# Layer 0 of a graph network on one core: another order of ScalarE's odd mixing slots

### Which function is being tuned?

```python
h = logmap0(proj(x, c), c)
h = batchnorm(conv1d(h, w_qkv, pad=2))             # 256 -> 768 channels
qkv = proj(expmap0(relu(h), c), c)
s = conv1d(conv1d(logmap0(qkv), w_dw), w_pw)        # by channel, then in groups
t2 = logmap0(proj(expmap0(concat([t, s])))) 
out = vk_q(relu(q), relu(k), v) / (sum(v) + 1e-15)
ft = conv1d(logmap0(proj(expmap0(out, c), c), c), w_res) + b_res
fx = proj(expmap0(ft, c), c)
...
x = x + gnn(xn, edge_index) + mix(xn)
x = x + ffn(layernorm(x))
```

### Which lines change?

In ScalarE's odd slots the order was: two roots (L996, L1000), relu (L1006), turned outputs' copy (L1013), residual products' copy (L1019), square (L1022). It is now: residual products' copy, relu, turned outputs' copy, two roots, turned rows' copy, square. The turned rows' copy (L965), with the load of the rows of two tiles later that follows it, was the first of the even slot (two slots old); it now acts on tiles one slot old, in the odd slot. The waits of each step are the same as before. TensorE and VectorE are unchanged.

```diff
@@ ScalarE's mix_slot, layer 0 @@
-                    t = at_slot(i, 2)
+                    t = at_slot(i, 8)
...
+                    t = at_slot(i, 11)
+                    if t is not None:
+                        act.wait_ge(s("ft_made"), g(t) + 1)
+                        if t >= 2:
+                            act.wait_ge(s(f"mix_stored{t % 2}"), 16 * parity_count(t - 2))
+                        act.activation(ft[:, t % 2, :], ps[0:PT, 6, D:2 * D], ACT.Copy).then_inc(s("ft_out"), 1)
+                    t = at_slot(i, 3)
+                    if t is not None:
+                        act.wait_ge(s("qkv_made"), g(t) + 1)
+                        if g(t) >= 3:
+                            act.wait_ge(s("o_ready"), g(t) - 2)
+                        ao.link(act.activation(cat[:, t % 3, 0:CH3].rearrange("p (a b) -> p a b", a=2), ps[0:PT, 0:2, 0:CH3 // 2], ACT.Relu))
+                        act.sem_inc(s("relu_done"), 1)
+                    t = at_slot(i, 9)
+                    if t is not None:
+                        act.wait_ge(s("o_turned"), g(t) + 1)
...
+                        act.activation(oT_ring[...], ps[:, 2, 0:4 * PT]..., ACT.Copy).then_inc(s("oT_ready"), 1)
+                    t = at_slot(i, 7)
+                    if t is not None:
+                        act.wait_ge(s("norms2_clipped"), g(t) + 1)
+                        act.activation(c(t, 5, 2), c(t, 5, 2), ACT.Sqrt).then_inc(s("norms_ready"), 1)
+                    t = at_slot(i, 9)
+                    if t is not None:
+                        act.wait_ge(s("on2_clipped"), g(t) + 1)
+                        act.activation(c(t, 15), c(t, 15), ACT.Sqrt).then_inc(s("on_ready"), 1)
+                    t = at_slot(i, 1)
                     if t is not None:
                         act.wait_ge(s("hin_turned"), g(t) + 1)
                         if g(t) >= 2:
                             act.wait_ge(s("qkv_made"), g(t) - 1)
                         act.activation(hT_ring[...], ps[:, 6, 0:2 * PT]..., ACT.Copy).then_inc(s("hT_ready"), 1)
                         if t + 2 < NM:
                             load_rows(t + 2)
...
-                    t = at_slot(i, 7)
...
-                    t = at_slot(i, 9)
...
-                    t = at_slot(i, 3)
...
-                    t = at_slot(i, 9)
...
-                    t = at_slot(i, 11)
...
                     t = at_slot(i, 3)
                     if t is not None:
                         ao.link(act.activation(junk[:, 0:CH3], cat[:, t % 3, 0:CH3], ACT.Square, accum_out=c(t, 0)))
```

More of the change, by code:

```diff
@@ L991, in mix_slot @@
                         act.dma_start(mix_d[:, g(t), :], ft[:, t % 2, :]).then_inc(s(f"mix_stored{t % 2}"), 16)
-                    t = at_slot(i, 7)
+                    t = at_slot(i, 11)
                     if t is not None:
-                        act.wait_ge(s("norms2_clipped"), g(t) + 1)
-                        act.activation(c(t, 5, 2), c(t, 5, 2), ACT.Sqrt).then_inc(s("norms_ready"), 1)
-                    t = at_slot(i, 9)
-                    if t is not None:
-                        act.wait_ge(s("on2_clipped"), g(t) + 1)
-                        act.activation(c(t, 15), c(t, 15), ACT.Sqrt).then_inc(s("on_ready"), 1)
+                        act.wait_ge(s("ft_made"), g(t) + 1)
+                        if t >= 2:
+                            act.wait_ge(s(f"mix_stored{t % 2}"), 16 * parity_count(t - 2))
+                        act.activation(ft[:, t % 2, :], ps[0:PT, 6, D:2 * D], ACT.Copy).then_inc(s("ft_out"), 1)
                     t = at_slot(i, 3)
@@ L1013, in mix_slot @@
                         act.activation(oT_ring[:, 4 * (t % 2):4 * (t % 2) + 4, :], ps[:, 2, 0:4 * PT].rearrange("p (k c) -> p k c", k=4), ACT.Copy).then_inc(s("oT_ready"), 1)
-                    t = at_slot(i, 11)
+                    t = at_slot(i, 7)
                     if t is not None:
[L1016 to L1019, removed]
+                        act.wait_ge(s("norms2_clipped"), g(t) + 1)
[6 more added lines that the diff above has]
+                    if t is not None:
+                        act.wait_ge(s("hin_turned"), g(t) + 1)
+                        if g(t) >= 2:
+                            act.wait_ge(s("qkv_made"), g(t) - 1)
+                        act.activation(hT_ring[:, 2 * (t % 2):2 * (t % 2) + 2, :], ps[:, 6, 0:2 * PT].rearrange("p (k c) -> p k c", k=2), ACT.Copy).then_inc(s("hT_ready"), 1)
+                        if t + 2 < NM:
+                            load_rows(t + 2)
                     t = at_slot(i, 3)
```

### What does the profiler show before the change?

One profiled execution on the slowest core, in us unless ns is written; L12 is line 12 of the kernel. 1 busy time (PEld: TensorE's weight loads), 2 busy tenths in 40 slices (PEclk: granted clock), 3 DMA queues, 4 the chain that ended last, 5 costly groups with the idle time before them and its releaser, 6 DMA issues.

```text
span 3123.4 us, 35503 instructions
## 1 busy us (share of the span) xinstructions
PE 2205.8 (71%) x8926; PEld 1604.7 (51%) x8926; DVE 1539.7 (49%) x3687; ACT 1586.5 (51%) x3866; POOL 1536.8 (49%) x1617
## 2 busy tenths in 40 slices
PE   2785668887887877877434567667776666668799
PEld 1563446665665655655323444445544444445558
DVE  8899736665666565655462123323332333334432
ACT  6411357775776756666442444444544445455520
POOL 2000466664665555556635665546655555556300
PEclk9897689997999988988766878888887878889889
DMA  7300233332333333333433333333333333333242
GB/s 187 107 25 17 77 95 100 103 103 79 108 108 96 101 92 94 97 91 97 130 109 90 101 108 91 100 91 101 110 98 90 92 96 93 101 94 112 81 105 75
DMA packets 145156, 300.23 MB, mean 96 GB/s; under 512 B 31588, under 2 KB 89618, under 8 KB 143087
## 3 DMA queue, kind: packets, MB, share of 16 engines
q0 software_dynamic: 75264, 205.62, 22.7%
q10 hardware_dynamic: 52000, 51.21, 5.4%
q1 hardware_dynamic: 17698, 41.13, 4.8%
HBM read 259.44 MB, written 38.40 MB: 95 GB/s over the span
## 4 chain that ended last, share of the span: by engine, by line
PE 29%; DVE 21%; another core or an unknown queue 20%; ACT 16%; issue 11%; ACTq 2%; DVEq 1%; DMA 1%; SPq 0%
PE ps L1443 12%; ACT arena_b L944 5%; ACT whole L946 3%; PE ps L1677 3%; DVE arena_a L1760 3%; PE ps L1576 3%; DVE arena_a L1761 2%; PE ps L1462 2%; DVE whole L2072 2%; PE ps L1581 2%; DVE whole L2126 1%; ACT arena_b L935 1%; PE ps L1560 1%; PE ps L1479 1%
## 5 line engine op out<-in xcount | busy, mean ns | idle before, releaser
L808 POOL DMA_INDIRECT whole<-table,arena_a x1568 | 1517.7, 968 | 1167.5 <-issue 439.1
L1443 PE MATMUL ps<-whole 128*125 x3968 | 1059.5, 419 | 288.4 <-issue 190.1
L1443 PEld LDWEIGHTS ps<-whole 128*125 128x125 f32 x3968 | 811.0, 209 | 490.1 <-issue 355.0
L2072 DVE TENSOR_TENSOR whole<-ps,whole 125x257 f32 (+1 forms) x496 | 210.2, 424 | 1236.2 <-remote 664.5
L944 ACT ACTIVATE arena_b<-iota_row,arena_a 128x125 f32<-128x125 f32 (+1 forms) x1496 | 459.0, 387 | 101.8 <-issue 60.3
L946 ACT ACTIVATE whole<-arena_b,ones 128x1000 f32<-128x1000 f32 (+1 forms) x248 | 279.8, 1128 | 8.8 <-ACT arena_b L944 0.7
L1462 PE MATMUL ps<-arena_b,whole 128*125 128x384 f32 x400 | 183.4, 587 | 0.0
L935 ACT ACTIVATE arena_b<-iota_row,arena_a 128x125 bf16<-128x125 f32 x488 | 153.6, 388 | 37.8 <-issue 32.2
L2126 DVE RECIPROCAL whole<-whole 125x512 f32<-125x512 f32 x50 | 167.7, 3353 | 2.8 <-DVE whole L2125 1.1
L1581 PE MATMUL ps<-arena_b,whole 125*128 125x257 f32 x400 | 106.7, 415 | 30.2 <-DVE whole L2275 29.5
L1576 PE MATMUL ps<-arena_b 128*125 128x512 f32 x200 | 127.7, 771 | 0.0
(11 more groups left out here) (436 smaller groups left out, 3145.8 us busy)
## 6 DMA issues: line engine op xcount, KB each, us to landing
whole<-table,arena_a POOLq DMA_INDIRECT x1568
arena_a<-table ACTq DMA_DIRECT2D x100, 125.0 KB
whole<-xn_rows ACTq DMA_DIRECT2D x50, 125.0 KB
mix_rows<-whole ACTq DMA_DIRECT2D x50, 125.0 KB
table<-whole ACTq DMA_DIRECT2D x50, 125.0 KB
arena_b<-in_x_dram ACTq DMA_DIRECT2D x50, 125.0 KB
arena_b<-mix_rows ACTq DMA_DIRECT2D x50, 125.0 KB
x_rows<-whole ACTq DMA_DIRECT2D x50, 125.0 KB
```

Of the source, the lines that this page charges most:

```text
L808: pool.indirect_dma_start(gat[:, GRP * slot + k, 0:D], None, table[l], bass.IndirectOffsetOnAxis(ap=s_dst[:, n:n + 1], axis=0)).then_inc(s ...
L1443: mm = pe.matmul(ps[0:PT, banks[at % len(banks)], 0:width], onehot[:, ROUND * (r % 2) + QS * k + n, :], gat[:, bass.ds(slots[QS * k + n], ...
L2072: dve.tensor_tensor(to, ps[0:PT, banks[at % len(banks)], 0:width].unsqueeze(1), to, ALU.add).then_inc(s("agg_added"), 1)
```

### What were the times without the change?

| | |
|---|---|
| time, median of 3 | 3138.98 us (3135.52 to 3139.51) |
| profiled execution, its own time | 3125.24 us |
| its span | 3123.4 us |
| PE busy | 2205.8 us (71%) |
| ACT busy | 1586.5 us (51%) |
| DVE busy | 1539.7 us (49%) |
| POOL busy | 1536.8 us (49%) |

### What did the forecast say?

ScalarE and TensorE were taken to form a loop in the mixing slots. 49 tiles times 1.3 us of waiting, 64 us, half counted as 32, less 6, gave 26 us more: 3165 us, 8 in 10 between 3122 and 3212 us.

### What happened to the run time?

The kernel now needs 1.3% more time.

| | before | after |
|---|---|---|
| median | 3135.59 us (20 runs) | 3174.2 us (20 runs) |
| lowest and highest | 3106.41 to 3164.28 us | 3141.21 to 3202.77 us |
| ratio, 95% interval | 1 | 1.0128 (1.0103 to 1.0153) |
| span of the profiled execution | 3123.4 us | 3191.6 us |

The ratio of 1.0128 is 40 us of 3135.59 us, 32 to 48 us by its interval; the medians are 38.6 us apart.

A forecast was written before the change was run, and what follows sets the result against it.

The forecast's parts named there:

- the wait of the turned rows' copy: ScalarE's odd slot: copy waits about 1.3 us for transposes behind 16 sum matmuls, against at most 0.6 to 0.9 us before.
- The sum: Mix branch: 49 tiles times 1.3 us is 64 us, half counted, 32 us, less 6 us: 26 us more, 3165 us.
- let half of it count: Mix tiles: average about 22 us against 16 tight, long waits hide delay, so 32 of 64 us were counted.
- The roots' delay: ScalarE's odd slot: roots about 1.8 us later, delaying VectorE's odd chain and its output for the next even slot.
- The gain of 6 us for banks freed earlier: Even slot: without the 0.38 us rows' copy ahead, ScalarE frees the products' banks earlier for TensorE; 6 us taken off.
- The residual products' copy going first: Head of ScalarE's odd slot: said to help TensorE little, as it is busy with sums until the transposes of L1490.

### Why was the prediction right, and where its steps were off?

The change put ScalarE's residual products' copy first in the odd slot, the roots behind relu and outputs' copy, and the turned rows' copy into the odd slot, a half earlier. The forecast was 3165 us, slower; measured were 3174.2 us, a ratio of 1.0128 (1.0103 to 1.0153).

**The main cause is the wait of the turned rows' copy.** The forecast said that its source is not ready in the odd slot, as TensorE turns the rows behind 16 sum matmuls, and that square, one-hot rows and the next even slot stand behind that wait. The runs show it outright. With this copy alone moved the kernel took 3174.7 us, ratio 1.0157 (1.0099 to 1.0216), and ScalarE's idle ahead of the copy went from 34.4 to 134.0 us. With nothing moved but a bare wait for the turned rows put ahead of the square it took 3152.04 us where the kernel before, run beside it, took 3120.52 us: 31.5 us between the medians, ratio 1.0182 (1.0094 to 1.027).

**Its size** came out near by two errors that met. The sum took 1.3 us for the wait of a tile, 49 times, 64 us, as if the copy had not waited before (it had, 0.7 us a tile), and let half of it count, 32 us. With the copy alone moved it waited 2.7 us a tile, 2.0 us or in all 100 us more than before, and the medians moved by 41 us: the wait was larger than the forecast's, and less than half of it was passed on. With the bare wait the medians moved by 32 us for 134 us of waiting ahead of the square, of which 17 us were saved ahead of the rows' copy. In the change itself the copy's idle grew by 60 us, to 94.3 us, and the medians moved by 39 us, but there the residual copy, now first, takes part of the waiting. That half would count was a guess and not worked out; which of the long waits elsewhere hide the rest was not tried apart.

**TensorE's clock** was not in the sum. With the change TensorE waited longer ahead of its products, and behind such a wait the granted clock was 0.50, the level of 1.2 GHz, where it had been 1.00: four products of 384 columns took 2.92 us after 3.88 us of idle, and in a slot of the kernel before 1.55 us after 1.18 us of idle. For the same 3577 matmuls TensorE was busy for 830.3 us in the mix stretch and not 801.5 us. With the roots put first in the change it was 832.2 us, with the rows' copy alone moved 811.1 us, and with the bare wait 805.0 us. As that last run lost its time with 3.5 us more of TensorE's work, the clock adds to the loss but is not its main cause.

**The roots' delay** was forecast as a second loss, VectorE's odd chain starting late. VectorE did wait, over 230 us where it had waited 13.2 us. But with the roots put first and all else as in the change, that wait fell to 18.5 us and the ratio stayed at 1.0151 (1.0106 to 1.0195): in the change the wait was slack. The likely reason is that VectorE's result is wanted by ScalarE in the next even slot, and ScalarE was late itself by the rows' copy. With that copy back in the even slot the picture is another. With the roots behind relu and outputs' copy the kernel took 3146.59 us, ratio 1.0083 (1.0047 to 1.0119), and with the roots ahead of them 3122.55 us, ratio 1.0006 (0.9965 to 1.0047); nothing else differs between the two, and their means are 18 us apart with a standard error of 5 us. So late roots cost some 20 us when the larger wait is away, and nothing measurable beside it: the costs do not add up.

**The gain of 6 us for banks freed earlier** was the step that failed. TensorE's idle ahead of the products, which wait for ScalarE's copy of the earlier products, went from 114.9 to 144.4 us. It was 161.2 us with the bare wait, where the rows' copy stayed in the even slot, and 129.8 us with that copy moved and the same wait: taking the copy out of the even slot does shorten this idle, but the later start of the slot lengthens it by more, and the times of the two runs (ratios 1.0182 and 1.0157) show no gain. 6 us is less than these intervals can resolve.

**The residual products' copy going first** was said to help little. Moved alone, it took 147 us more of ScalarE's idle onto itself (35.5 to 182.7 us), among others from the relu (68.1 us before), and the ratio was 1.0006 (0.9965 to 1.0047).

The Trainium skill, Perfetto Trace Analysis, section "Identifying the Most-Contended Engine", advises to find the engine with the highest occupancy and to work on that first, and to judge TensorE by its share of the peak rate and by the busy share of its weight loads, not by that of its matmuls. The trace agrees as far as busy shares go: of the 800 us from 500 to 1300 us before, ScalarE was busy for 541 us, VectorE for 497 us, GpSimd for 484 us and TensorE's weight loads for 473 us (its matmuls for 641 us), and it was a wait put into ScalarE's queue that lengthened the kernel.

### What carries over to other kernels?

A step moved earlier in an in-order queue takes its wait along, and everything behind it pays: before moving it, look up on the producer's queue when its source is made and what stands ahead of that. The amount of idle time after a change does not name its cause: here taking some 215 us of VectorE's idle away gave nothing back, while 100 us more of idle ahead of one copy on ScalarE cost about 40 us. A wait that costs nothing beside a larger one can cost when that is gone: late roots cost nothing measurable in the change and some 20 us without the rows' move. A longer wait of TensorE can also lower its granted clock for the matmuls behind it, so compare its busy time for the same matmuls. A bare wait, put in without moving anything, is a clean test of such a cause.

### What did the runs show beside it?

ScalarE stands at times for about 10 us though what it waits for seems to be there. In the timeline of after, where L990, the residual products' copy, needs the products of L1479:

```profile
539.78 1.89 PE L1479 MATMUL ps<-arena_b,whole 128*125 128x256 f32 x8
...
541.51 3.63 PE L1443 MATMUL ps<-whole 128*125 x16
...
549.20 0.39 ACT L990 ACTIVATE whole<-ps 125x256 f32<-125x256 f32 x1 [10.14 <-remote]
...
549.72 0.65 PE L1490 MATMUL ps<-ident,whole 125*128 125x125 f32 x2 [4.58 <-ACT whole L990]
```

By its row L1479 is through at 541.67 us, and L990 starts at 549.20 us. But the ends of matmuls in these rows are modelled. The trace also keeps when each semaphore was raised: that of L1479 at 549.17 us, and those of the two sums of L1443 behind it at 549.26 and 549.36 us. So ScalarE waited for TensorE's signal here, and "remote" stands for it. What held TensorE's signals back for 7.5 us is open.

One candidate is the fetch of instructions. The Trainium skill, Runtime: NRT & Kernel Launch, section "Instruction fetch mechanics", says that an engine's instructions are fetched in blocks of 16 KiB and that this is mostly hidden. The page of the profile counts 83 packets with 1.36 MB on one instruction queue and 111 with 0.91 MB on the other, so about 16 KB and 8 KB each, with the change and without. Between 539.6 and 549.2 us one such packet ran, at 540.35 us for 0.31 us, and none near the end of the stop, so no fetch is seen to end it; this was not tried apart. Before the change ScalarE has such waits too: its longest ended by "remote" were 16.4 us ahead of the relu and 11.2 us ahead of L978, a copy in the even slot.
